# A transformer layer on 8 cores: x3 turned by TensorE, h2's sums of squares on VectorE, raw attention weights loaded in quarters

### What is the reference?

```python
def attention(x, W_q, W_kv, W_o):              # x already layernormed
    q  = (x @ W_q.T).reshape(B, S, 16, 128)
    kv = (x @ W_kv.T).reshape(B, S, 16, 128)
    qf  = l2_normalize(fft(q));  kvf = l2_normalize(fft(kv))
    kvf = cumsum(kvf, axis=1)                   # over the tokens
    v = ifft(qf * kvf).real.reshape(B, S, D)
    return v @ W_o.T

def ffn(x, W_fc, W_proj):                      # x already layernormed
    w1, w2 = ternary(W_fc), ternary(W_proj)     # groups of 64: round(w / mean|w|), clip to -1..1, times mean|w|
    h = square(relu(x @ w1.T))                  # 8192 wide
    return (h * rsqrt(mean(square(h)) + eps)) @ w2.T

x = x + layernorm(attention(layernorm(x)))      # the kernel calls this x2; layernorm(x2) is x3
x = x + layernorm(ffn(layernorm(x)))            # relu(..)**2 is h2
```

### What was edited?

The product of h2 with itself is gone from TensorE. VectorE squares h2 in 16 pieces per group, adds them in f32 into one 512-wide sum in the first three passes of the projection, splits the sum into two bf16 halves, and 8 small matmuls per group add them over the partitions. x3 is turned by TensorE against the identity, one bank at a time, in the output stage with a delay of three tiles; ScalarE copies the banks out, for the first group right to where the FFN reads them, for the others to a buffer that SyncE stores to HBM in the turned layout. The last two tiles are turned in the first units of the FFN. The transposing loads are gone, and one plain load per group takes their place. The output stage has six banks in place of seven, and its ScalarE and VectorE programs are reordered. The raw attention weights are loaded in quarters, one piece in each step and behind the tile's own moves, in place of 2 MB at every fourth step. The raw output weights are loaded in halves.

```diff
-NORM_BANK, FOLD_BANK, TERN_BANK, GRAM_BANK = 5, 6, 7, 6
+NORM_BANK, FOLD_BANK, TERN_BANK, SUM_BANK = 5, 6, 7, 7
+H4D = (0, 6, 12, 16)
 BB = (6, 3, 4, 0, 5, 1, 2)
-FB = (4, 0, 5, 1, 2, 3)
+OB = (3, 4, 0, 5, 1, 2)
+FB = (1, 2, 3, 4, 0, 5)
+TURN_BANK = 6
...
-    x3s = nc.dram_tensor("x3s", [SEQ, D], BF16, kind="Internal").ap()
+    x3s = nc.dram_tensor("x3s", [NTT, P, 2048], BF16, kind="Internal").ap()
...
-                pe.wait_ge(s_rw[part % 2], NDMA * (part // 2 + 1))
+                pe.wait_ge(s_rw[part % 2][kp // 4], 2 * NDMA * (part // 2 + 1))
...
+            def x3_turn(tt, c):
+
+                pe.wait_ge(s_x3, tt + 1)
+                if 4 * tt + c:
+                    pe.wait_ge(s_xc, 4 * tt + c)
+                for b in range(4):
+                    k = 4 * c + b
+                    h = pe.matmul(bk(TURN_BANK)[:, b * P:(b + 1) * P], x3b[tt % 2][:, k * P:(k + 1) * P], c_id,
+                                  start=True, stop=True)
+                h.then_inc(s_xt, 1)
+
             for tt in range(NTT):
                 g = tt // 4
                 pe.wait_ge(s_qvl[g % 2], NDMA * (g // 2 + 1))
                 for c in range(4):
-                    w = 64 + 4 * tt + c
-                    v = w - 7
-                    if v >= 64:
-                        pe.wait_ge(s_y, v - 63)
+                    v = 4 * tt + c
+                    if v >= 6:
+                        pe.wait_ge(s_y, v - 5)
                     for t in range(NK):
                         o = t * T + tt % 4 * P
-                        h = pe.matmul(bk(BB[w % 7]), qvb[g % 2][:, o:o + P], wof[t][:, c * T:(c + 1) * T],
+                        h = pe.matmul(bk(OB[v % 6]), qvb[g % 2][:, o:o + P], wof[t][:, c * T:(c + 1) * T],
                                       start=(t == 0), stop=(t == NK - 1))
                     h.then_inc(s_b, 1)
+                    if tt >= 3:
+                        x3_turn(tt - 3, c)
                 tern_pair(NA + tt)
+            for c in range(4):
+                x3_turn(13, c)
...
+            def h2_sums(g):
+
+                pe.wait_ge(s_hl2, 2 * g + 2)
+                if g:
+                    pe.wait_ge(s_ms, g)
+                else:
+                    pe.wait_ge(s_tsop, NTERN // 2)
+                for tt in range(4):
+                    for i in range(2):
+                        h = pe.matmul(bk(SUM_BANK)[:, 2 * tt:2 * tt + 2], hilo[i][:, tt * P:(tt + 1) * P],
+                                      c_b64[:, 0:128:64], start=(i == 0), stop=(i == 1))
+                h.then_inc(s_hs, 1)
+
             for g in range(NG):
-                x3 = x3T[g % 2]
-                pe.wait_ge(s_x3T[g % 2], NDMA * NK * (g // 2 + 1))
+                x3 = x3T[g % 2].rearrange("p (t k q) -> p t k q", t=4, q=P)
+                if g:
+                    pe.wait_ge(s_x3T[g % 2], NDMA * ((g + 1) // 2))
+                else:
+                    pe.wait_ge(s_xc, 16)
...
+                    if fc_turn(g, s):
+                        x3_turn(*fc_turn(g, s))
...
-                            if tt == d:
-                                if kc == 0:
-                                    if 4 * g + d:
-                                        pe.wait_ge(s_dg, 4 * g + d)
-                                    else:
-                                        pe.wait_ge(s_y, 63)
-                                for k8 in range(8):
-                                    k = 8 * kc + k8
-                                    o = k * T + tt * P
-                                    h = pe.matmul(bk(GRAM_BANK)[:, 0:P], h2[:, o:o + P], h2[:, o:o + P],
-                                                  start=(k == 0), stop=(k == NM - 1))
-                                if kc == 7:
-                                    h.then_inc(s_gram, 1)
+                        if d == 3 and kc == 4:
+                            h2_sums(g)
...
+                nmr(tt, ln2, mv2[tt % 2], r2[tt % 2], nm2[tt % 2])
                 if tt:
                     x2_make(tt - 1)
-                nmr(tt, ln2, mv2[tt % 2], r2[tt % 2], nm2[tt % 2])
+                tern(NA + tt)
                 if tt:
                     nmr(tt - 1, ln3, mv3[(tt - 1) % 2], r3[(tt - 1) % 2], nm3[(tt - 1) % 2])
-                tern(NA + tt)
...
+            def h4_add(g, c):
+
+                n = 16 * g + c
+                if c == 0:
+                    ve.wait_ge(s_h2, 64 * g + 64)
+                    if g:
+                        ve.wait_ge(s_hl2, 2 * g)
+                if n:
+                    ve.wait_ge(s_acc, 4 * n)
+                a = h2[:, c * 2048:(c + 1) * 2048]
+                ve.tensor_tensor(h4, a, a, op=ALU.mult).then_inc(s_h4, 1)
+                ve.wait_ge(s_h4, n + 1)
+                for i in range(4):
+                    b = h4[:, i * T:(i + 1) * T]
+                    if i or c:
+                        ve.wait_ge(s_acc, 4 * n + i)
+                        ve.tensor_tensor(acc, acc, b, op=ALU.add).then_inc(s_acc, 1)
+                    else:
+                        ve.tensor_copy(acc, b).then_inc(s_acc, 1)
+
+            def h4_split(g):
+
+                ve.wait_ge(s_acc, 64 * g + 64)
+                if g:
+                    ve.wait_ge(s_hs, g)
+                ve.tensor_copy(hilo[0], acc).then_inc(s_hl2, 1)
+                ve.wait_ge(s_hl2, 2 * g + 1)
+                ve.tensor_tensor(hilo[1], acc, hilo[0], op=ALU.subtract).then_inc(s_hl2, 1)
...
+                    if d < 3:
+                        for c in range(H4D[d], H4D[d + 1]):
+                            h4_add(g, c)
+                    if d == 2:
+                        h4_split(g)
+                    if d == 3:
+                        ve.wait_ge(s_hs, g + 1)
+                        if g:
+                            ve.wait_ge(s_ve, 4 * g)
+                        ve.tensor_reduce(msq, bk(SUM_BANK)[:, 0:8].rearrange("p (t h) -> p t h", h=2), axis=AX.X,
+                                         op=ALU.add).then_inc(s_ms, 1)
...
-                        if tt == 3:
-                            ve.wait_ge(s_gram, i + 1)
-                            if i:
-                                ve.wait_ge(s_ms, i)
-                            ve.tensor_tensor(gd, bk(GRAM_BANK)[:, 0:P], c_id, op=ALU.mult).then_inc(s_dg, 1)
-                            ve.wait_ge(s_dg, i + 1)
-                            ve.tensor_reduce(ms4[d], gd, axis=AX.X, op=ALU.add).then_inc(s_ms, 1)
...
+            def x2_io(tt):
 
                 se.dma_start(out=x2s[tt * P:(tt + 1) * P, :], in_=yb[tt % 2]).then_inc(s_x2st[tt % 2], NDMA)
                 if tt + 2 < NTT:
                     xres_load(tt + 2)
+
+            def x3_make(tt):
                 if tt == 0:
                     se.wait_ge(s_qvst[0], 16 * NDMA)
                     se.wait_ge(s_qvst[1], 16 * NDMA)
                 se.wait_ge(ln3[4], tt + 1)
                 if tt >= 2:
-                    se.wait_ge(s_x3st[tt % 2], NDMA * (tt // 2))
+                    se.wait_ge(s_xt, 4 * tt - 4)
                 se.activation(x3b[tt % 2], yb[tt % 2], AF.Identity, bias=nm3[tt % 2],
                               scale=r3[tt % 2]).then_inc(s_x3, 1)
-                se.wait_ge(s_x3, tt + 1)
-                se.dma_start(out=x3s[tt * P:(tt + 1) * P, :], in_=x3b[tt % 2]).then_inc(s_x3st[tt % 2], NDMA)
+
+            def x3_copy(tt, c):
+
+                se.wait_ge(s_xt, 4 * tt + c + 1)
+                if tt < 4:
+                    dst = x3T[0][:, tt * 2048 + c * T:tt * 2048 + (c + 1) * T]
+                else:
+                    dst = xst[tt % 2][:, c * T:(c + 1) * T]
+                    if tt >= 6 and c == 0:
+                        se.wait_ge(s_xst[tt % 2], NDMA * ((tt - 4) // 2))
+                se.copy(dst, bk(TURN_BANK)).then_inc(s_xc, 1)
 
             xres_load(0)
             xres_load(1)
             for tt in range(NTT):
+                turn = tt >= 2
                 rstd(tt, ln2, mv2[tt % 2], lg2, r2[tt % 2])
-                if tt:
-                    x3_root(tt - 1)
                 se.wait_ge(ln2[4], tt + 1)
                 if tt >= 2:
                     se.wait_ge(s_x2st[tt % 2], NDMA * (tt // 2))
                     se.wait_ge(s_x3, tt - 1)
                 for c in range(4):
-                    se.activation(yb[tt % 2][:, c * T:(c + 1) * T], bk(BB[(64 + 4 * tt + c) % 7]), AF.Identity,
+                    se.activation(yb[tt % 2][:, c * T:(c + 1) * T], bk(OB[(4 * tt + c) % 6]), AF.Identity,
                                   bias=nm2[tt % 2], scale=r2[tt % 2]).then_inc(s_y, 1)
+                if turn:
+                    x3_copy(tt - 2, 0)
+                tern_abs(NA + tt)
+                if turn:
+                    x3_copy(tt - 2, 1)
+                if tt:
+                    x3_root(tt - 1)
+                    x2_io(tt - 1)
+                tern_sign(NA + tt)
+                if turn:
+                    x3_copy(tt - 2, 2)
                 if tt:
                     x3_make(tt - 1)
```

(139 more changed lines are left out.)

10 lines of the change are left out of this document (4 added, 6 removed).

### Where does the old version spend its time?

One profiled execution on the slowest core, in us unless ns is written; L12 is line 12 of the kernel. 1 busy time (PEld: TensorE's weight loads), 2 busy tenths in 40 slices (PEclk: granted clock), 3 DMA queues, 4 the chain that ended last, 5 costly groups with the idle time before them and its releaser, 6 DMA issues.

```text
span 3032.2 us, 39727 instructions; the slowest of 8 cores (3003.1 to 3032.2 us)
## 1 busy us (share of the span) xinstructions
PE 2760.7 (91%) x14336; PEld 1337.8 (44%) x14336; DVE 1127.8 (37%) x1620; ACT 1080.4 (36%) x1265; POOL 173.0 (6%) x320
## 2 busy tenths in 40 slices
PE   3688999988985669999999999999999999999996
PEld 2344455543432334444444444444444444444442
DVE  4547888876664468883001210000210000210001
ACT  4466777764543368882001220001220001220001
POOL 0001111110000011220000000000000000000000
PEclk8899999999998889999999999999999999999998
DMA  6347777779699699995654764544754444644442
GB/s 196 92 75 149 158 165 163 164 149 215 179 186 192 181 227 208 220 256 166 164 158 150 233 239 155 163 141 152 229 186 142 150 140 145 221 166 149 145 147 97
DMA packets 204284, 516.66 MB, mean 170 GB/s; under 512 B 45248, under 2 KB 61632, under 8 KB 194368
## 3 DMA queue, kind: packets, MB, share of 16 engines
q1 hardware_dynamic: 146304, 262.43, 30.4%
q0 software_dynamic: 48576, 192.96, 28.8%
q10 hardware_dynamic: 9216, 58.72, 5.6%
HBM read 480.51 MB, written 117.44 MB: 197 GB/s over the span
## 4 chain that ended last, share of the span: by engine, by line
PE 74%; DMA 6%; DVE 6%; ACT 5%; SPq 4%; issue 4%; ACTq 0%; DVEq 0%; POOL 0%; POOLq 0%
PE pall L484 29%; PE pall L469 24%; PE pall L376 12%; SPq L1094 4%; PE pall L436 3%; DMA arena<-w2t 2%; PE pall L327 2%; PE pall L498 2%; DVE arena L522 1%; DVE arena L525 1%; ACT arena L730 1%; DMA arena<-qvs 1%; DMA arena<-xn 1%; ACT arena L736 1%; ACT arena L756 1%
## 5 line engine op out<-in xcount | busy, mean ns | idle before, releaser
L484 PE MATMUL pall<-arena 128*128 128x512 bf16 x4096 | 904.9, 379 | 1.4 <-DVE arena L689 1.4
L469 PE MATMUL pall<-arena 128*128 128x512 bf16 x4096 | 893.4, 379 | 11.6 <-DVE arena L525 11.5
L469 PEld LDWEIGHTS pall<-arena 128*128 128x128 bf16 x4096 | 397.3, 98 | 499.5 <-issue 29.4
L484 PEld LDWEIGHTS pall<-arena 128*128 128x128 bf16 x4096 | 395.5, 98 | 455.7 <-issue 1.9
L376 PE MATMUL pall<-arena 128*128 128x512 bf16 x2048 | 504.4, 389 | 46.5 <-ACT arena L771 18.3
L699 DVE BATCH_NORM_STATS2 small<-pall 128x6 f32<-128x512 f32 x64 | 44.7, 699 | 887.5 <-PE pall L484 887.5
L927 ACT CAST arena<-pall 128x512 bf16<-128x512 f32 x64 | 37.5, 586 | 906.4 <-DVE small L699 906.4
L915 ACT ACTIVATE arena<-pall 128x512 bf16<-128x512 f32 x256 | 152.1, 594 | 531.4 <-PE pall L469 531.0
L689 DVE TENSOR_TENSOR arena<-arena 128x512 bf16<-128x512 bf16 x256 | 108.5, 424 | 567.5 <-ACT arena L915 567.4
L376 PEld LDWEIGHTS pall<-arena 128*128 128x128 bf16 x2048 | 197.8, 100 | 263.5 <-issue 66.3
L436 PE MATMUL pall<-arena 128*128 128x512 bf16 x1024 | 230.2, 387 | 67.9 <-DMA arena<-qvs 44.6
(11 more groups left out here) (61 smaller groups left out, 1368.8 us busy)
## 6 DMA issues: line engine op xcount, KB each, us to landing
arena<-w2s SPq DMA_DIRECT2D x128, 1024.0 KB, 5.5
arena<-w1s SPq DMA_DIRECT2D x98, 1024.0 KB, 6.3
arena<-xn ACTq DMA_DIRECT2D x32, 1024.0 KB, 9.9
arena<-w2t POOLq DMA_DIRECT2D x64, 512.0 KB, 8.2
w2s<-arena POOLq DMA_DIRECT2D x64, 512.0 KB, 5.7
arena<-w1t POOLq DMA_DIRECT2D x64, 512.0 KB, 17.3
w1s<-arena POOLq DMA_DIRECT2D x64, 512.0 KB, 17.5
x2s<-arena ACTq DMA_DIRECT2D x16, 1024.0 KB, 10.9
```

The source lines that it names most:

```text
L469: h = pe.matmul(b, w[:, o:o + P], x3[:, k * T:(k + 1) * T], start=(k == 0), stop=(k == NK - 1))
L484: h = pe.matmul(b, h2[:, o:o + P], w[:, :, k8, :], start=(k == 0), stop=(k == NM - 1))
```

### What were the times without the change?

| what | before |
|---|---|
| time, median of 3 runs | 3048.86 us |
| the profiled execution | 3033.92 us |
| span of its slowest core | 3032.2 us |
| TensorE busy | 2760.7 us (91%) |
| VectorE busy | 1127.8 us (37%) |
| ScalarE busy | 1080.4 us (36%) |
| product of h2 with itself, TensorE (L498) | 78.1 us busy, 1.9% of the chain |
| idle of TensorE, output stage, for the load of qvs | 44.6 us, once |
| store of x2, issue to landing, median of 16 | 10.9 us |
| mean granted clock of TensorE on that core | 0.968 |

### Did it help?

The kernel now needs 4.7% less time.

The changed kernel took 2903.51 us (median of 4 runs, 2900.34 to 2905.4). Its ratio to the kernel before, run on the same chip, is 0.9533 (95% interval 0.949 to 0.9575), 4.7% faster. The forecast was 2925 us with a range of 2890 to 2968. Ratios, and the medians given for the experiments, leave out executions in which the cores of one half of the chip ran at a lower granted clock, which happened to several of these kernels.

What follows compares the result with a forecast made beforehand. The prediction took TensorE to bound the kernel. Its terms, 57 - 2 (h2's sums) + 44 (output stage) + 12 (raw loads) = 111 us, took 3034 to about 2925 us, range 2890 to 2968.

Steps and rivals of the forecast that it cites:

- The term for h2's sums: First projection: moving h2's product with itself off TensorE saves 57 us; the small sums cost about 2 us.
- VectorE hides the work: First projection: VectorE's squaring and adding, 58 us a group, hides, as it now works 13.09 us in 235.
- The output stage, forecast at 44 us: Output stage: shorter waits for qvs and ScalarE, plus clock gain, less turning, net 44 us.
- 40 us of the wait for qvs: Output stage: with transposing loads gone from SyncE's queue, 40 of 44.6 us gained, 5 us kept.
- 10 of the wait for y: Output stage: of TensorE's 22.3 us wait on ScalarE, 10 us gained.
- What turning costs: Output stage: turning x3 adds 256 TensorE matmuls of 128 columns, at 0.056 us each, 14 us.
- The clock: Output stage: granted clock, 0.88 there, should give back some 8 us of TensorE's busy time.
- The raw loads, forecast at 12 us: Ternary-tile waits, 36.2 us, partly queue behind 2 MB of raw weights; quarters free perhaps 12 us.
- The strongest way to no gain: Output stage: later x2 store delays y, VectorE delays projection statistics; tiles 20 us or more, near 3030 us; within 2% 0.06.

Runs made afterwards that it cites:

- the two other parts of the change alone: Kernel before with h2's sums on VectorE and raw loads in quarters, x3 still turned by transposing loads: median 2970.07 us, ratio 0.9781.

### Why was the prediction right, and where its terms were off?

The main cause of the measured outcome: two kinds of work left the path of TensorE, and both were measured alone. The transposing loads of x3 held the DMA engines: with plain loads of as many bytes in their place (the turning left out), the output stage fell from 338.9 to 287.9 us and the kernel to 0.9812 of its time; the changed kernel's stage is 273.8 us, with the turning on TensorE. The product of h2 with itself was pure TensorE time: put back into the changed kernel it made the time from the first to the last projection matmul 1603.6 us instead of 1547.8. A third, smaller part is the raw weights in quarters: with whole loads put back the changed kernel took 2922.71 us instead of 2903.51. Times of a stage are of the slowest core of each profile unless said otherwise.

**The term for h2's sums, 57 us less 2, was right.** It was read off the gap of 0.45 us behind each of 128 blocks, and the projections gave back 55.8 us. That VectorE hides the work was right too, though each f32 addition over 512 columns took 692 ns where 600 had been estimated, so a group costs VectorE about 63 us (43.6 + 19.6 for the two loops) instead of 58. It had about 200 us to do it in, from the first projection matmul at 1324 us to the small sums at 1525.

**The output stage, forecast at 44 us, gave 65.1.** The forecast put the 44.6 us wait for qvs down to the place of that load behind the transposing loads in one queue. This was half of the mechanism. SyncE did need 121.3 us to issue the 16 transposing loads, and the load of qvs stood behind them. But with that load moved ahead of them and nothing else changed, the output stage became only 19 us shorter in the mean of the eight cores (332.9 to 313.9 us), and on the slowest core not at all (338.9 to 342.0): the wait for qvs vanished, and the wait for y grew, in the mean from 24.9 to 40.2 us and on the slowest core from 22.3 to 65.4. Plain loads instead of the transposing ones brought 50 us in the mean, with the queue in its old order. So the larger part of the loss was one of capacity. In 160 us of this stage the queue with the transposes kept the 16 DMA engines for 54.8% of their time to move 3.38 MB, 39 GB/s; with plain loads the same queue moved 5.23 MB in 12.2%, 268 GB/s. The store of x2 and the load of qvs shared those engines, and whichever was last held TensorE. Even with plain loads TensorE still waited 26.0 us for qvs: the load was issued 102 us earlier, but took 86.9 us to land beside the other queues.

The size was short by 21 us. The forecast counted 40 us of the wait for qvs and 10 of the wait for y. Measured: 34.4 of the first (10.2 remained, since the last load of qvs is issued at 907.85 us, after tile 7's turn, and took 25.2 us to land) and all 22.3 of the second. And it left out a third wait in that stage: 23.9 of the 36.2 us on ternary tiles lay between 710 and 1090 us, 14.8 of them behind the last output tile, where TensorE waits for ScalarE's absolute values of the last tile. In the changed kernel the stage has no such wait. Most of the 14.8 us only changed their name: the 9.8 us of waiting for the copies of turned banks now stand there, and from the end of the last output matmul to the first one of the FFN it is 15.0 us instead of 18.1. What removed the other 9 us stays open. They stayed with plain loads (20.3 us in all) and with the two other parts of the change alone (18.9); they were also gone when the old order of the two programs was put back into the changed kernel, so the new order is not needed for it. The sum: 90.8 us of these three waits became 20.0 with the wait for turned banks, 12.3 us of turning came in, and the last 6.6 of the 65.1 us are what is left, near the 6.9 us by which TensorE's busy time in the stage fell apart from the turning (247.94 us before, 253.36 with the 12.3 of turning).

The Trainium skill, "DMA: Bandwidth & Descriptors", section "Latency and other measured facts", gives a transposing DMA with a non-contiguous middle dimension an effective 261 GB/s, measured on one kernel. This case's trace shows no such rate: while SyncE's queue carried the transposing loads alone, it moved 1.75 MB in 53.2% of 121.4 us of the engines, 27 GB/s. Whether the two shapes can be compared no run here shows.

**What turning costs was right.** 256 matmuls at 0.056 us were forecast as 14 us; the chain shows 0.22 us for each four, and 56 of the 64 turns lie in the stage, 12.3 us. Left out were the 9.8 us in which TensorE waits for ScalarE's copy of the one turned bank, behind the last output tile. The clock did give something back, as forecast: its granted share in the stage rose from 0.88 to 0.96 once TensorE idled less. At 0.93 with plain loads (TensorE busy for 84% of the stage) and 0.88 with only the queue reordered (74%, as before) it went with the idle time.

**The raw loads, forecast at 12 us, gave 14 to 19, and by another wait.** Between the two profiles the attention stage and the folding of W_o together became 14.4 us shorter, and with whole loads put back the medians differ by 19.2 us, of two batches. That the size came near was luck, for the forecast sought them in the 36.2 us that TensorE waits on ternary tiles. They lay in TensorE's wait for ScalarE's squares in the attention stage: 23.4 us before, 4.4 changed, 23.5 with whole loads put back. ScalarE works in order, so its 24.7 us of waiting for a ternary tile's load (7.9 changed, 24.8 with whole loads) delays what stands behind. The halves of W_o give 6 to 7 us of that back, as the folding of W_o waits longer for its loads (3.5 to 9.1 us).

**The strongest way to no gain** was that the later store of x2, behind copies that wait for TensorE, would hold up y. It did not: ScalarE waited 3.8 us for that store in all, which landed in 6.1 us at the median instead of 10.9. The transposes do not account for all of that, as plain loads alone left 10.1 at the median and 15.6 instead of 28.2 at the worst. The worry about ScalarE's order was sound in kind but had the sign reversed: with the old order of ScalarE's and VectorE's programs put back into the changed kernel TensorE waited 45.2 us instead of 9.8 for the copies, and the stage grew from 273.8 to 312.2 us. The new order is what lets the turning fit in.

In sum, 111 us were forecast and 128.9 us came between the two profiles (145.4 between the medians, 2903.51 us being still in the range); the 18 us lie in the output stage (21 more than forecast) and the attention stage (2 more, net of W_o), and the projections (1 more), less 4 us of a longer first FFN and the 2.5 us of start and tail.

Still open is what made the transposing loads slow. They read rows of 256 bytes where their plain replacements read rows of 1024, and no run tried plain loads in short rows. By the packets of the two profiles (143 ns for 241 bytes against 52 ns for 917) the short rows alone would account for a factor of at most 3.8 of the ten, if a short plain packet holds an engine no longer than a long one; this is an estimate.

### What carries over to other kernels?

When a DMA is late, look at how long the engines were held for the bytes moved, queue by queue, as well as at the order of the queue: reordering alone was worth 19 us of the output stage in the mean of the cores, and nothing on the slowest, while plain loads were worth 50. And look at all cores before reading a small difference: the slowest one of a run can be an outlier. A transposition of bf16 tiles for a kernel bound by TensorE may still be cheapest on TensorE, 0.22 us for each bank of 128 x 512 here and 0.59 us of ScalarE for its copy, if the engine that copies the bank out meets it at the right place of its own order. Small matmuls wedged between large ones cost their full time on a saturated TensorE, and an engine that is idle for most of its time can take the work, even where it needs more time for it (VectorE's busy time rose by 252 us to save 56).

### What did the hardware show that was not expected?

- Transposing loads of 128 KB in rows of 256 bytes held the DMA engines for about ten times as long for each byte as plain loads of as many bytes in rows of 1024 (27 against 281 GB/s of the engines' time on the profiled cores; 23 to 33 against 239 to 280 over all cores). Other transfers issued beside them landed later: the store of x2 in 23.5 us against 11.7 with plain loads, a ternary tile in 26.1 against 17.4.
- SyncE needed 121.3 us to issue 16 transposing loads, and 19.1 us for 16 plain ones.
- A plain load of 2 MB took 86.9 us to land with plain loads ahead of it and 35.0 us behind the transposing ones, though it was issued 102 us earlier; it had 13.1% of the engines' time beside two busier queues. On all eight cores of that run it took 67.7 to 90.0 us.
- The plain replacement hardly lowered the median landing of all 16 stores of x2 (10.1 against 10.9 us), but it lowered the worst (15.6 against 28.2), and the wait for y was gone.
- VectorE's addition of a bf16 row of 512 to an f32 one took 692 ns, against 2.28 us for four times as many columns in f32: more than a quarter. An estimate from these two rows is that 0.16 us of each addition do not depend on its length.
